# The second FFN product by Strassen's scheme, earlier loads of B, and stores of the residual from ScalarE's queue

## The diff under test

The second product takes two tiles of tokens and half of the output columns at a time. Activations are cut in 2 x 2 blocks (tile, half of the features) and weights in 2 x 2 blocks (half of the features, 512 columns), and 7 block products take the place of 8. One half of the output is made for all tiles, and then the other. A unit is one pair of tiles and a quarter of the features: 7 positions of 8 matmuls. There are 64 units, 4 of them in one result. The transposed activation blocks of the first half go to HBM and are read again for the second. GpSimd makes the sums of w2 blocks in fp8 during the first product, and three of the five sums of activation blocks in each unit; VectorE makes the other two. The seven products are combined by ScalarE, VectorE and GpSimd. The transposes use one PSUM bank in place of two. In the state space stage the four loads of B stand in the sync engine's queue around one load of wxt at a chunk's last step but one, and the stores of the residual are issued by ScalarE.

```diff
@@ -30,6 +30,11 @@
 W2S = 1024
 NW2 = 128
 NG1 = NFS * NTB
+NPAIR = NTB // 2
+NQ = 4
+NU = NPAIR * NQ
+SLOT = [4, 5, 1, 6, 7, 0, 8]
+BLOCKS = [(0, 0), (1, 1), (0, 1), (1, 0)]
 YR = 20
 UR = 6
...
-    wq2_h = dram("wq2_s", [NDQ, 128, NFC * 512], FP8)
+    wf_h = dram("wf_s", [14, 128, NFC * 256], FP8)
+    at_h = dram("at_s", [NU * 4, 128, 1024], BF16)
+    y0_h = dram("y0_s", [NTB, 128, D // 2])
     bc_h = dram("bc_s", [NCH, 2 * NST * TC])
...
@@ -414,7 +441,7 @@
                     in_=bc_h[c, 4096 + g * 1024:4096 + (g + 1) * 1024]
                     .partition_broadcast(128)).then_inc(s_cl[g], 16)
 
-    def sp_r1_store(e, tb):
+    def r1_store(e, tb):
         e.wait_ge(s_r1, tb + 1)
         e.dma_start(out=r1_h[tb, :, :], in_=tok[tb % 2]).then_inc(s_rst[tb % 2], 16)
 
@@ -436,12 +463,12 @@
         sp_wxt(e, 3)
         for k in range(NK):
             c, dh = divmod(k, ND)
+            if dh == 14 and c + 1 < NCH:
+                sp_b_loads(e, c + 1, 0, 2)
             if k + 4 < NK:
                 sp_wxt(e, k + 4)
-            if dh == 2 and c >= 1:
-                sp_r1_store(e, 2 * c - 2)
-            if dh == 3 and c >= 1:
-                sp_r1_store(e, 2 * c - 1)
+            if dh == 14 and c + 1 < NCH:
+                sp_b_loads(e, c + 1, 2, 4)
             if dh == 6 and c + 1 < NCH:
                 if c >= 1:
                     e.wait_ge(s_xq, 2 * c - 1)
@@ -464,14 +491,11 @@
                 else:
...
                 if c + 1 < NCH:
                     e.wait_ge(s_mt, misc[("x", c + 1, 7)] + 1)
                 sp_token(e, c, 1)
             if dh == 15 and c + 1 < NCH:
...
 
+    def w2_block(j):
+
+        n, r = divmod(j, 4)
+        dq = n // 16 * 2 + (1 if r in (1, 3) else 0)
+        fc = (32 if r in (1, 2) else 0) + n % 16 * 2
+        return w2_h[dq, :, fc * 512:fc * 512 + 1024]
+
+    def b_piece(n, r):
+        if r == 1 and n < 16:
+            return wf[1][:, n * 1024:(n + 1) * 1024]
+        return bs[n % 2][r]
+
+    def forms_stored(e, n, pieces=range(4)):
+        for r in pieces:
+            k = (n + 1, 2 * max(n - 15, 0), 2 * max(n - 15, 0), 2 * (n + 1))[r]
+            if k:
+                e.wait_ge(s_bst[r], 16 * k)
+
     def sp_v2(e, j):
         if j >= 3:
             e.wait_ge(s_v2s, j - 2)
-        e.dma_start(out=gp[j % 3],
...
+    def sp_forms_store(e, j):
+        n, r = divmod(j, 4)
+        p, jj = divmod(n, 16)
+        todo = [[(4, b_piece(n, 0))], [(1, b_piece(n, 1)), (0, fo[0])],
+                [(2, fo[1]), (3, fo[2])], [(6, fo[3]), (5, fo[4])]][r]
+        if p == 0 and r in (1, 2):
+            return
+        if r == 0:
+            e.wait_ge(s_v2s, j + 1)
+        else:
+            e.wait_ge(s_bf, 5 * n + (0, 1, 3, 5)[r])
+        for pos, src in todo:
+            e.dma_start(out=wf_h[7 * p + pos, :, jj * 1024:(jj + 1) * 1024],
+                        in_=src).then_inc(s_bst[r], 16)
+
...
+    def sp_at_store(e, g):
+        u, b = divmod(g, 4)
+        e.wait_ge(s_x2e, g + 1)
+        e.dma_start(out=at_h[g, :, :], in_=av[u % 2][b]).then_inc(s_ats[u % 2], 16)
+
+    def sp_at_loads(e, u):
+        e.wait_ge(s_m2, 7 * (u - 1))
+        if u == NU:
+            e.wait_ge(s_ats[0], 64 * NU // 2)
+            e.wait_ge(s_ats[1], 64 * NU // 2)
+        for b in range(4):
+            e.dma_start(out=av[u % 2][b], in_=at_h[4 * (u - NU) + b, :, :]
+                        ).then_inc(s_al[u % 2], 16)
+
+    def sp_form(e, pos, q):
+        e.wait_ge(s_m2, 7 * (NU - NQ + q) + pos + 1)
+        if q >= 2:
+            e.wait_ge(s_wf[pos][q % 2], 16)
+        e.dma_start(out=wf[pos][:, q * 4096:(q + 1) * 4096],
+                    in_=wf_h[7 + pos, :, q * 4096:(q + 1) * 4096]
+                    ).then_inc(s_wf[pos][q % 2], 16)
+
...
+        for g in range(4, 4 * NU):
+            sp_g_piece(e, g)
+            if g == 12:
+                e.wait_ge(s_fin, 2)
+                e.dma_start(out=b2b, in_=b2_h[:].partition_broadcast(128)).then_inc(s_b2, 16)
+            sp_at_store(e, g - 4)
+            if g % 16 == 11 and g > 16:
+                sp_y0_store(e, g // 16 - 1)
+            if g == 4 * NU - 1:
+                for pos in range(7):
+                    sp_form(e, pos, 0)
+        for g in range(4 * NU - 4, 4 * NU):
+            sp_at_store(e, g)
+        for q in (1, 2):
+            for pos in range(7):
+                sp_form(e, pos, q)
+        sp_at_loads(e, NU)
+        for pos in range(7):
+            sp_form(e, pos, 3)
+        sp_at_loads(e, NU + 1)
+        for u in range(NU + 2, 2 * NU):
+            sp_at_loads(e, u)
+            if u == NU + 2:
+                sp_y0_store(e, NPAIR - 1)
...
                     act_softplus(e, k + 2, step)
+            if dh in (2, 3) and c >= 1:
+                r1_store(e, 2 * c - 4 + dh)
             for n in range(4):
                 act_decay(e, k, 2, n)
...
     def act_v2(e, j):
-        dq = j // 32
+        n, r = divmod(j, 4)
         e.wait_ge(s_v2l[j % 3], 16 * (j // 3 + 1))
...
+            e.wait_ge(s_bf, 5 * (n - 1))
+            forms_stored(e, n - 2, (0, 1))
         e.wait_ge(s_v2r, j + 1)
-        e.activation(out=dst, in_=gp[j % 3], func=AF.Sign, bias=magn[:, 0:1],
+        e.activation(out=b_piece(n, r), in_=gp[j % 3], func=AF.Sign, bias=magn[:, 0:1],
                      saturate=False).then_inc(s_v2s, 1)
 
-    def act_t2(e, tile, k):
-        g = tile * 8 + k
-        if k == 0 and tile == 0:
...
+    def act_t2(e, g):
+        u, b = divmod(g, 4)
+        if g == 0:
             e.wait_ge(s_m1, (NFS - 1) * NTB)
-        if k == 0 and tile == 1:
+        if g == 4:
+            e.wait_ge(s_m1, NG1)
+        if b == 0 and u >= 2:
+            e.wait_ge(s_m2, 7 * (u - 1))
+            e.wait_ge(s_ats[u % 2], 64 * (u // 2))
+        e.wait_ge(s_t2, g + 1)
+        e.activation(out=av[u % 2][b], in_=tbank[1], func=AF.Copy).then_inc(s_x2e, 1)
+
...
+    def act_copy(e, v, i):
+
+        pos, dst = [(0, 0), (1, 1), (2, 2), (5, 3)][i]
+        e.wait_ge(s_m2, 7 * (NQ * v + 3) + pos + 1)
+        if i == 0 and v == 0:
+            for g in range(4):
+                e.wait_ge(s_gs[g], 16 * NG1 // 4)
             e.wait_ge(s_gx, NG1)
-            for i in range(4):
-                e.wait_ge(s_gs[i], 16 * NG1 // 4)
-        if k == 0 and tile >= 2:
-            e.wait_ge(s_m2, (tile - 1) * NDQ)
-        e.wait_ge(s_t2, g + 1)
-        e.activation(out=xq2t[tile % 2][:, k * 1024:(k + 1) * 1024], in_=tbank[g % 2],
...
     def act_ffn(e, kr):
         for i in range(NTB, NG1):
             act_gelu(e, i)
             fs, tb = divmod(i, NTB)
-            if 1 <= fs < NFS - 1 and tb % 2 == 0:
+            if 1 <= fs < NFS - 1 and tb in (1, 3, 5, 7, 9, 11, 13, 14):
                 act_w1(e, (fs - 1) * 8 + tb // 2)
             if v2_at(i) is not None:
                 act_v2(e, v2_at(i))
-            if i - (NG1 - NTB) == 1:
-                rstd_of(e, kr, 0, 1, epsc)
-            if 5 <= i - (NG1 - NTB) < 13:
-                act_t2(e, 0, i - (NG1 - NTB) - 5)
-        rstd_of(e, kr + 1, 1, NTB - 1, epsc)
-        for tile in range(NTB):
-            if tile + 1 < NTB:
-                for k in range(8):
...
+        def quantise2(g):
+            u, b = divmod(g, 4)
+            tile = 2 * (u // NQ) + BLOCKS[b][0]
             e.wait_ge(s_gl[g % 3], 16 * (g // 3 + 1))
             put(e.tensor_scalar(out=gp[g % 3], in0=gp[g % 3], scalar1=mn2[:, tile:tile + 1],
                                 scalar2=qa2[:, tile:tile + 1], op0=ALU.subtract, op1=ALU.mult))
+            if g == 0:
+                forms_stored(e, NW2 // 4 - 1)
+                e.wait_ge(s_bf, 5 * NW2 // 4)
             if g >= 2:
                 e.wait_ge(s_t2, g - 1)
             e.tensor_scalar(out=xq2[g % 2], in0=gp[g % 3], scalar1=MAGIC, scalar2=-MAGIC,
                             op0=ALU.add, op1=ALU.add).then_inc(s_xq2, 1)
+
+        def sum_of(u, which):
+            a = av[u % 2]
+            blocks_ready(e, u, 2 if which == 0 else 4)
+            if which == 0:
+                e.tensor_add(a[4], a[0], a[1]).then_inc(s_sd, 1)
+            else:
+                e.tensor_add(a[7], a[3], a[1]).then_inc(s_sd, 1)
 
         def bias1(i):
...
+        def combine(v, step):
+
+            pos, src, dst, op = [(3, 2, 4, ALU.add), (4, 2, 5, ALU.add),
+                                 (4, 0, 2, ALU.subtract), (6, 3, 0, ALU.add)][step]
+            e.wait_ge(s_ca, 4 * v + (3, 3, 3, 4)[step])
+            e.wait_ge(s_m2, 7 * (NQ * v + 3) + pos + 1)
+            if step == 2:
+                e.wait_ge(s_cb, 4 * v + 2)
+            if step == 3:
+                e.wait_ge(s_cb, 4 * v + 3)
+                e.wait_ge(s_pc, 4 * v + 1)
+            e.tensor_tensor(out=ct[dst], in0=ct[src], in1=ps[pos], op=op).then_inc(s_cb, 1)
+
+        def finish_y(v, part):
+
+            pair = v % NPAIR
+            half = v // NPAIR
+            tt, n, src = [(1, 0, 5), (0, 0, 6), (0, 1, 1), (1, 1, 2)][part]
```

(257 more changed lines are left out.)

218 lines of the change are left out of this document (82 added, 136 removed).

## What the kernel has to compute

```python
x = L0_attn_x                                   # (8, 2048, 2048) float32
x = x + _layernorm(_L0_attn_ref(_layernorm(x)))  # state space model
x = x + _layernorm(_L0_ffn_ref(_layernorm(x)))   # quantised FFN
...
# _L0_attn_ref: dt = softplus(x W^T), B and C from the same projection; for each t
h = A_bar * h + B_bar * x_t[..., None]          # 2048 channels x 16 states
y_t = jnp.einsum('bdn,bn->bd', h, C_t) + D * x_t
...
# _L0_ffn_ref, d_model 2048, d_ff 8192
def _bitlinear(x, w, b):
    xn = _layer_norm(x)
    xq = _activation_quant(xn)      # integers -128..127 over a scale for each token
    wq = _weight_quant(w)           # -1, 0 or 1 times one scale
    return jnp.einsum('bsd,fd->bsf', xq, wq) + b
h = _bitlinear(x, w1, b1)
h = jax.nn.gelu(h, approximate=False)
return _bitlinear(h, w2, b2)
```

## The kernel as it stood

| | |
|---|---|
| times of 3 runs | 3956.81, 3957.93 and 4286.47 us |
| the profiled execution | 3951.94 us; span of the slowest core 3950.4 us |
| granted TensorE clock, mean of the cores | 0.953 to 0.959 |
| busy of the span | PE 3458.9 us (88%), DVE 2882.4 (73%), ACT 2326.5 (59%), POOL 1914.3 (48%) |
| FFN stages, 2100 to 2800 us | PE 700.0 us busy of 700, clock 1.00 |
| second product, 3000 to 3900 us | PE 871.6 us busy of 900, DVE 311.6, ACT 128.5, POOL 15.1 |
| moved | 700.02 MB, 177 GB/s on average; 80 to 114 GB/s in the second product |

### Profiler output for the unedited kernel

One profiled execution on the slowest core, in us unless ns is written; L12 is line 12 of the kernel. 1 busy time (PEld: TensorE's weight loads), 2 busy tenths in 40 slices (PEclk: granted clock), 3 DMA queues, 4 the chain that ended last, 5 costly groups with the idle time before them and its releaser, 6 DMA issues.

```text
span 3950.4 us, 61164 instructions; the slowest of 8 cores (3931.6 to 3950.4 us)
## 1 busy us (share of the span) xinstructions
PE 3458.9 (88%) x18692; PEld 2304.7 (58%) x18692; DVE 2882.4 (73%) x3289; ACT 2326.5 (59%) x4188; POOL 1914.3 (48%) x1543
## 2 busy tenths in 40 slices
PE   6887887878878688887869999999999999999998
PEld 5776777767767577776754444444444444444443
DVE  4989999999998899999987777777774333333332
ACT  5877878778788787877856777777431111111110
POOL 5978888888887788888851222222200000000000
PEclk9898999999999899899989999999999999999999
DMA  6776464464644636446354788988555333233331
GB/s 209 245 218 199 150 220 154 169 205 150 225 149 139 225 137 215 158 163 228 141 202 159 258 259 258 286 285 281 184 176 175 101 98 115 86 118 107 96 107 38
DMA packets 167620, 700.02 MB, mean 177 GB/s; under 512 B 18816, under 2 KB 27648, under 8 KB 122752
## 3 DMA queue, kind: packets, MB, share of 16 engines
q1 hardware_dynamic: 146000, 603.56, 46.2%
q0 software_dynamic: 20912, 92.28, 7.1%
q10 hardware_dynamic: 384, 0.26, 0.0%
HBM read 577.28 MB, written 118.75 MB: 176 GB/s over the span
## 4 chain that ended last, share of the span: by engine, by line
PE 52%; DVE 25%; issue 11%; ACT 7%; DMA 3%; DVEq 1%; POOL 0%; ACTq 0%; SPq 0%; POOLq 0%
PE pb L1525 21%; PE pb L1548 20%; DVE pb L1077 11%; DVE hcb L1093 6%; PE pb L1440 4%; ACT pb L700 3%; PE pb L1456 3%; DMA r_s<-tok 2%; DVE hcb L1077 2%; PE pb L1414 1%; PE pb L1503 1%; DVE bnst L986 1%; DVE res L1264 1%; DMA cbf<-bc_s 1%; ACT wsl L620 1%
## 5 line engine op out<-in xcount | busy, mean ns | idle before, releaser
L1303 POOL TENSOR_TENSOR ub<-dxt,bbf 128x1024 f32<-128x1024 f32 x512 | 1214.8, 2384 | 60.5 <-DMA bbf<-bc_s 41.9
L1440 PE MATMUL pb<-xlt,wxt 128*128 128x256 f32 x4096 | 942.8, 385 | 77.2 <-DVE dtb L1061 75.9
L700 ACT ACTIVATE pb<-dtb,appT 128x255 f32<-128x255 f32 x2048 | 847.1, 461 | 206.6 <-DVE pb L1077 102.8
L1077 DVE TENSOR_TENSOR_SCAN pb<-pb,ub 128x1024 f32<-128x1024 f32 x384 | 880.1, 2292 | 92.6 <-ACT pb L700 64.8
L1548 PE MATMUL pb<-w2s,xq2t 128*128 128x512 fp8e4 x4096 | 908.2, 380 | 0.0
L1525 PE MATMUL pb<-w1s,xq1t 128*128 128x512 fp8e4 x4096 | 888.4, 380 | 9.3 <-DVE hb L1209 9.3
L1440 PEld LDWEIGHTS pb<-xlt,wxt 128*128 128x128 f32 x4096 | 768.0, 192 | 194.2 <-issue 96.8
L1456 PE MATMUL pb<-identT,hcb 128*128 128x128 f32 x4096 | 586.1, 307 | 335.0 <-DVE hcb L1093 333.5
L1456 PEld LDWEIGHTS pb<-identT,hcb 128*128 128x128 f32 x4096 | 546.2, 161 | 378.2 <-issue 376.5
L1525 PEld LDWEIGHTS pb<-w1s,xq1t 128*128 128x128 bf16 x4096 | 400.7, 98 | 492.2 <-issue 13.3
L1548 PEld LDWEIGHTS pb<-w2s,xq2t 128*128 128x128 bf16 x4096 | 397.0, 98 | 458.2 <-issue 5.7
(11 more groups left out here) (112 smaller groups left out, 2893.3 us busy)
## 6 DMA issues: line engine op xcount, KB each, us to landing
wxt<-wxpt SPq DMA_DIRECT2D x128, 1024.0 KB, 8.9
wsl<-w1t SPq DMA_DIRECT2D x72, 1024.0 KB, 7.4
wsl<-w2t SPq DMA_DIRECT2D x64, 1024.0 KB, 6.5
gp<-w2t SPq DMA_DIRECT2D x128, 512.0 KB, 5.2
g_s<-gb SPq DMA_DIRECT2D x256, 256.0 KB, 3.5
gp<-g_s SPq DMA_DIRECT2D x128, 512.0 KB, 4.7
w1r<-w1t POOLq DMA_DIRECT2D x112, 512.0 KB, 5.9
tok<-x SPq DMA_DIRECT2D x32, 1024.0 KB, 10.5
```

Of the source, the lines that this page charges most:

```text
L700: e.activation(out=a_ps[g % 2][:, n * TC + 1:(n + 1) * TC], in_=dtb[k % 3][:, 1:TC], func=AF.Exp, scale=app[:, dh * NST + s:dh * NST + s + ...
L1077: e.tensor_tensor_scan(out=out, data0=a_ps[g % 2], data1=ub[:, u:u + 4 * TC], initial=0.0, op0=ALU.mult, op1=ALU.add).then_inc(s_sc, 1)
L1303: e.tensor_mul(ub[:, at_:at_ + 4 * TC].rearrange("p (n t) -> p n t", n=4), dxt[k % 2].unsqueeze(1).to_broadcast([128, 4, TC]), bbf[:, j * ...
L1440: mm = e.matmul(x_ps, wxt[k % 2][:, dc * 128:(dc + 1) * 128], xlt[c % 2][:, dc * TC:(dc + 1) * TC], start=(dc == 0), stop=(dc == ND - 1))
```

## A guess before measuring

TensorE was taken to bound the second product, which gives 110 + 35 - 65 - 10 - 16 - 5 - 10, about 39 us; with perhaps 12 us from the state space stage, some 50 us: 3906 us, between 3862 and 3965.

## On the chip

Slower: a run takes 5.4% more time than it did.

The changed kernel took 4171.81 us (median of 4 runs) against 3957.37 us for the kernel before: a ratio of 1.0543, 95% interval 1.0522 to 1.0564, so 5.4% slower.

A forecast was written before the change was run, and what follows sets the result against it.

The forecast's parts named there:

- The saving: Second product: 512 of 4096 matmuls go, worth 110 us at 0.216 us each.
- the lengths of VectorE's passes: Second product: 1.5 us for each quantised block, eight passes of 0.7 to 0.75 us to combine and finish a result.
- 65 us of waits: Second product, first half: two TensorE stalls of about 4 us for each of eight results.
- 10 us where the product begins: Start of the second product: a further 10 us stall because its second unit can't be prepared early.
- The second half: Second product: output passes and finish take nearly two units of 12 us; perhaps 2 us per result, 16 us.
- Between the halves: Second product: 5 us lost for reloading weights.
- The first product: GpSimd's 160 additions, 2.4 us each, 384 us, just fit in 640 us where it is one quarter busy.
- the way to slower that was named: First product: fp8 sums taking GpSimd twice as long, 770 us, don't fit and add 130 us: 4035 us.
- The state space stage: GpSimd waits 41.9 us for B there; earlier loads give back perhaps 12 us.
- The tail: After the last matmul: finishing two tiles in place of one adds 10 us.

## Review

### Why the prediction was wrong

The forecast was 3906 us, between 3862 and 3965, with a chance of 0.10 for slower by over 2%. The kernel took 4171.81 us, 5.4% slower.

**The main cause.** GpSimd's three sums of activation blocks in each unit delay VectorE, and VectorE is the engine that TensorE waits for. They do it in two ways. They hold up VectorE's passes that read SBUF twice or run at the fast rate: beside GpSimd a pass of 0.69 us took 2.60 us, and one of 0.81 us took 2.60; over the product VectorE was busy 225 us longer with the same 673 instructions than where the sums were left out. And GpSimd's combining of the products stands behind the sums, so that VectorE waited 45.2 us for it. The runs take both away together, so what each costs TensorE is not measured; in the units between results only the first acts, with 15 waits of 2.3 us in the first half, all of them gone without the sums. With GpSimd's sums left out the kernel fell from a ratio of 1.054 to 0.998, some 220 us, and the second product from 1138 to 1163 us to 947 to 964. With the same three sums given to VectorE, so that nothing is left out, the product took 1000 to 1010 us. The kernel is not slower by chance: on another chip it was again 5.1% slower than the kernel before.

**The saving was priced rightly.** The forecast gave 110 us for 512 matmuls less, at 0.216 us each. In stretches without waits the new scheme's matmuls run at that rate: a unit took 13.9 us with GpSimd's sums left out, as forecast.

**The step that failed: the lengths of VectorE's passes.** The prediction took 1.5 us for a quantised block and 0.7 to 0.75 us for each pass that combines or finishes, from rows of the kernel before. There GpSimd did almost nothing in this stage (16.3 us busy from 3000 to 3900 us, where the page before gives 15.1), and the scale and bias read PSUM. It checked that each engine's work fits into a unit, and put what the two do to each other at nothing, but for one wait: that VectorE's last combination stands behind three GpSimd sums was in it. (Its eight passes for a result also leave out the four of the statistics, 0.69 us each.) In the first half it forecast 65 us of waits, two of about 4 us for each of eight results, and 10 us where the product begins. The trace has 141.5 us: 10 us at the beginning, 13.9 us at each of seven ends of results, 97 us in all, and 34 us in the units between, where nothing was forecast. Without GpSimd's sums 54.2 us were left: 10.5 at the beginning and 6.2 at each of the seven ends. So where and why TensorE waits at the end of a result was seen, and what the sums add to it was not.

The page "SBUF — State Buffer" of the Trainium skill, section "Who interferes with whom", states the first of the two ways: "A DVE instruction with two SBUF inputs contends with a GpSimd instruction that reads SBUF". The same section of the Trainium skill also says that the two-port performance modes of VectorE, which a `tensor_scalar` can enter, contend with GpSimd, that whichever starts first holds the shared ports for its whole instruction, and that other VectorE instructions with at most one SBUF input don't contend. The trace agrees: the sum of two blocks takes 0.69 to 2.60 us, the first pass of the quantising 0.81 to 2.60, the statistics 0.69 always. In one place VectorE's sum started 0.06 us behind GpSimd's and ended 0.55 us behind its end.

**The second half was mis-sized.** The forecast gave 2 us for each of eight results, 16 us in all; the trace has seven waits of 10.3 to 15.1 us, 93 us in all. Between two sums VectorE took 28.6 us (3825.5 to 3854.1), for passes whose undisturbed lengths add up to about 17. With GpSimd's sums left out 13.9 us were left, so the forecast was right for undisturbed passes. The order of VectorE's work matters as well: with the output passes moved into two later units those waits fell to 11 us, and the second product took 1059 to 1067 us in place of 1138 to 1163, although GpSimd's sums stayed. So in the second half taking away either of the two, GpSimd's sums or the order, ends most of these waits. In the first half the order was changed only together with moving the sums to VectorE.

**The clock was not in the sum.** After a wait of 2.29 us, 8 matmuls took 3.08 us in place of 1.89, and after 12.75 us, 49 took 13.57 in place of 10.6. The first matmuls there take up to 0.43 us in place of 0.216, the lower of the clock's two levels (1.2 and 2.4 GHz). Of 330 us lost in the second product 258 are waits. The other 72 us, 1.8 behind each of 40 waits, are by this working mostly the clock: over stretches of some 200 us of the stage the granted clock is 0.86 to 0.90 on the slowest core, where it was 0.98 to 1.00.

**Between the halves** 5 us were forecast for reloading weights, and TensorE waited 19.9 us. By the trace not the weights were late, but the first activation blocks, which stand behind 14 weight loads in the same queue. No run changed their order; the wait is 21 to 25 us in the other kernels with the new scheme.

**The first product** was said to just fit. GpSimd's 160 additions of weight blocks in fp8 took 2.0 us each, 318 us, less than the 384 forecast, so the way to slower that was named (twice as long) did not come. The product still grew by 6 to 19 us on the eight cores. In the stretch read (2140 to 2260 us) the chain runs through the loads of w1, which GpSimd issues and waits for in one order with its additions; that this makes the growth was not tested.

**The state space stage** was to give 12 us. With the earlier loads of B and the stores from ScalarE's queue alone, on the kernel before, the ratio was 1.0004 (0.9976 to 1.0031). GpSimd's 41.9 us of waiting for B went, and its waiting for ScalarE, which feeds VectorE there too, grew from 127.7 to 196.2 us.

**The tail**, what follows the last matmul, was forecast 10 us longer and is 6.4 us longer.

With the sums on VectorE, the output passes spread and two blocks quantised ahead, the second product took 925 to 934 us on six cores, about 40 us under the kernel before. So a little over a third of the 110 us is left in the stage even then; 75 us of waits remain on the core that was read (14.9 where the product begins, 21.9 between the halves, 38 in short waits for quantised blocks), where the kernel before has 28.4. The whole kernel measured 0.9995 (0.9947 to 1.0044). Whether another split of the work keeps more was not tried.

### What to carry to other kernels

Before work is given to an idle GpSimd, list the VectorE passes that will run beside it: those with two SBUF inputs and the fast ones are to be priced with GpSimd's instruction added (here 0.7 to 2.6 us); the statistics and the combining with a PSUM operand, which read SBUF once, were not held here (0.69 us always). A pass moved from PSUM to SBUF operands changes its class: the scale and bias went from 0.75 to 1.20 us in the first half, and back to 0.75 without GpSimd's sums. What VectorE needs from GpSimd should not stand behind GpSimd's long work. And where TensorE follows a chain on VectorE, put what the next unit needs ahead of what finishes the last one, because each wait costs more than its own length: here 1.8 us more on average, by the estimate above, for matmuls at the lower clock.

### What the runs showed that was not expected

- The hold reaches tiny passes as well: an addition of 128x2 elements took 1.97 us beside GpSimd's sum, and 0.16 us at the end of the kernel, where GpSimd rests.
- It goes both ways: GpSimd's sum of 2.11 us took 2.57 when VectorE's pass stood in between.
- Moving 192 passes from GpSimd to VectorE, the busier of the two, made the kernel 4% faster.
- GpSimd's passes with two operands of 128x1024 elements differ little by type: additions in fp8 took 2.0 us and in bf16 2.1, multiplications in fp32 2.4 in the kernel before.
